# Attention of layers 0 and 3 on one Trainium2 core: projection pieces and outputs issued in halves over two slots, evictions one slot later, turned softmax sums carried by the copies of turned heads

## The chip, the cores and the metric

The kernel runs on one core of a Trainium2 chip. The core has TensorE (PE, matrix products into PSUM), VectorE (DVE), ScalarE (ACT), GpSimd (POOL) and SyncE (SP, transfers). Each works off its own instructions in order; they meet only at semaphores. The metric is the device time of the whole program in microseconds (us), median of several runs.

## The reference, cut to what matters

The program is four layers; each adds an attention and a feed-forward part to the residual `x`. The change touches only the attention of layer 0 and of layer 3, which compute the same thing: 8 batches of 256 tokens, 16 heads of 16 channels, causal softmax.

```python
Q = (X @ Wq.T + bq).reshape(B, S, H, d_head) * scale
K = (X @ Wk.T + bk).reshape(B, S, H, d_head) * scale
V = (X @ Wv.T + bv).reshape(B, S, H, d_head)
scores = jnp.einsum('bqhd,bkhd->bhqk', Q, K)
scores = jnp.where(causal[None, None], scores, -jnp.inf)
attn = jax.nn.softmax(scores.astype(jnp.float32), axis=-1).astype(X.dtype)
out = jnp.einsum('bhqk,bkhd->bqhd', attn, V).reshape(B, S, D)
return out @ Wo.T + bo
...
x = x + _L0_attn_ref(xn, ...) + _L0_ffn_ref(xn, ...)
```

## The kernel before

`program` runs the layers one behind the other. `attention_small` is called twice, as `a0` and `a3`, with nothing else running beside it but GpSimd's sends of token rows for the experts (`send`, four for every eight heads) and, in layer 0, the load of the experts' weights. The next stage begins when all engines have left the block.

Work goes by **slots**, one for each of the NH = 128 (batch, head) pairs, after a lead of 13 slots. Every engine runs the same loop over `SLOTS_ALL`, and in each slot issues what falls due; so the order on each engine is written by hand through the slot numbers. Four heads make a **quad** (QD = 4), eight a **half batch** `hb` (HC = 8, one of the two 128-channel halves of a batch), two batches a **chunk** (32 slots). All is float32.

What a head passes through:

- **Scores** (PE, L1399 and L1403): in slots 3, 7, 11, ... PE makes the scores of the next quad, four heads at a time, one into each of the four `ring` banks. It waits until DVE has read the quad before (`max_ready`).
- **Maxima** (DVE, `maxima`, L1547): in each slot DVE reads one `ring` bank in two instructions (128 and 256 columns, since the causal upper part is not computed), adds the mask and leaves the row's scaled minimum in `nmax`; each writes an accumulator, a row of its own in the trace.
- **Exponentials** (ACT, `exps`, L1493): two activations a head, with the sums in `rsum`.
- **Turns** (PE, `turn`, L1410): three transposes into one of two banks `ppT`, even heads in `ppT0`, odd in `ppT1`; then the **copy** to `pT` in SBUF, 384 columns wide, by ACT for even heads (L1501) and by DVE for odd ones (L1560).
- **Probabilities times values** (PE, `values`, L1441), a quad at a time into `pv`.
- **Sums**: once per half batch DVE inverts `rsum` (`inverse`), GpSimd spreads the inverses over 16 channels (`rwide`), PE turns that (`turn_gain`, L1420) into the bank `pj`, DVE copies it to `gain` (L1565) and multiplies `pv` by it (`weigh`, L1572) into `oT`.
- **Output** (PE, `output`, L1451): once per batch four matrix products into all 512 columns of `pj`; DVE adds them to `x` (`add_out`, L1578).

The projections run ahead of the heads: a chunk has four **pieces** (`piece`, L1371), q and k for each of two channel halves, each two products of 512 columns into `pj`. A q piece is evicted by DVE (`keep_queries`, L1519); a k piece by ACT into `ke` (L1482) and behind that by DVE into `ko` (L1526). Once per half batch PE projects the values into `pj` (L1382) and DVE evicts them (`copy_values`, L1538).

All eight PSUM banks are taken: four `ring`, two `ppT`, one `pv`, one `pj`. So pieces, value projections, turned sums and outputs share `pj`, and each waits in `bank_free` until the one before is evicted. Each eviction stands, on ACT and DVE, in the same slot in which PE makes the thing; ACT even puts it ahead of that slot's exponentials:

```python
AT = (-13, -10, -5, -1)
# ACT, in each slot
i = piece_at(slot)
if i is not None and PIECES[i][2]:
    keep_even(i)
if 0 <= slot + 3 < NH:
    exps(slot + 3)
if 0 <= slot < NH and slot % 2 == 0:
    copy_p(slot)
```

Of the kernel before, what the change touches and what calls it, by code (L numbers as in the profile page):

```python
# [9 lines left out]
ALU = mybir.AluOpType  # L10
# [7 lines left out]
P = 128  # L18
D = 256
# [1235 lines left out]
def attention_small(nc, name, const, xT, w, scale, send, resident=()):  # L1255
# [4 lines left out]
    LEAD = 13  # L1260
# [3 lines left out]
    with ExitStack() as ctx:  # L1264
# [10 lines left out]
        gain = [sp.sb(f"gain{i}", [P, SEQ]) for i in range(2)]  # L1275
        pT = [sp.sb(f"pT{i}", [P, SC]) for i in range(NPT)]
# [18 lines left out]
        gain_done = sp.sem("gain_done")  # L1295
        gain_ready = sp.sem("gain_ready")
# [10 lines left out]
        AT = (-13, -10, -5, -1)  # L1307
# [6 lines left out]
        def piece_at(slot):  # L1314

            for i, at in enumerate(AT):
                c, left = divmod(slot - at, 2 * HS)
                if left == 0 and 0 <= c < NC:
                    return 4 * c + i
            return None  # L1320
# [11 lines left out]
        SLOTS_ALL = range(-LEAD, NH + 6)  # L1332

        with nc.Block() as block:
# [6 lines left out]
            def _(pool):  # L1341
# [4 lines left out]
                for hb in range(NB * KD):  # L1346
                    pool.wait_ge(rinv_ready, hb + 1)
                    after(pool, gain_done, hb - 1)
# [6 lines left out]
            def _(pe):  # L1355
                sent = {"q": 0, "k": 0, "values": 0, "gain": 0, "out": 0}

                def bank_free():
# [4 lines left out]
                    after(pe, gain_ready, sent["gain"])  # L1363
                    after(pe, added, sent["out"])

                def piece(i):
                    c, k_out, n = PIECES[i]
                    bank_free()
                    sent["qk"[n]] += 1
                    for k in range(KD):  # L1370
                        last = nc.tensor.matmul(pj[:, :], w[("wq", "wk")[n]][:, k, k_out * P:(k_out + 1) * P],  # L1371
                                                xT[:, k, c * CHUNK:(c + 1) * CHUNK], start=(k == 0), stop=(k == KD - 1))
                    last.then_inc(piece_done, 1)
# [32 lines left out]
                def turn(H):  # L1406
                    pe.wait_ge(exp_ready, H + 1)
                    after(pe, odd_copied if H % 2 else even_copied, H // 2)
                    for i in range(3):
                        last = nc.tensor.transpose(ppT[H % 2][:, i * P:(i + 1) * P], s[:, H % RING, i * P:(i + 1) * P],  # L1410
                                                   ident[:, :])
                    last.then_inc(turned, 1)

                def turn_gain(hb):

                    pe.wait_ge(rwide_ready, hb + 1)
                    bank_free()
                    sent["gain"] += 1
                    for t in range(QT):
                        last = nc.tensor.transpose(pj[:, t * P:(t + 1) * P],  # L1420
                                                   rwide[hb % 2][:, t, :, :].rearrange("p h d -> p (h d)"), ident[:, :])
# [1114 lines left out]
```

## Time and profile before

| | us |
|---|---|
| Median of 3 runs | 2564.33 |
| Lowest, highest run | 2555.06, 2567.75 |
| The profiled execution's own time | 2558.43 |
| Its span, first to last instruction | 2556.6 |
| PE busy in the span | 1982.5 (78%) |
| DVE busy | 1349.8 (53%) |
| ACT busy | 1244.1 (49%) |
| POOL busy | 727.5 (28%) |

Busy time is the time in which an engine has an instruction in work; a busy PE is not PE at its peak, since products are pipelined. The two attention stages are found by their lines: layer 0 from its first piece at 82.96 us to its last add, 309.50, and layer 3 from 2141.95 to 2367.23. All other stages are the same code in both kernels.

In the rows further down PEld is PE's weight load, which the trace lists apart; a matrix product in float32 stands there as two instructions. "[1.54 <-PE a_pj L1451]" says that the engine was idle for 1.54 us ahead of the row, and that PE's instruction of line 1451 on tile `pj` ended the wait.

### The profile page before, as it was taken

The numbers are of one execution on the slowest core, as the hardware profiler recorded it, in microseconds if no ns is written. First come the engines' busy times: TensorE is split into PE (matmuls) and PEld (weight loads), VectorE is DVE, ScalarE is ACT, GpSimd is POOL, SyncE is SP. The second block draws the span as 40 slices with busy tenths as digits, with TensorE's granted clock in tenths as the row PEclk, the third lists the DMA queues.
The fourth block names the chain that finished last, engine by engine and source line by source line (L and its number), as shares of the span: only waits on it lengthen the run. The fifth ranks groups of instructions, "written<-read, shape, count | busy, mean of one in ns | idle before, by whom it ended". The sixth has DMA issues, their size and how long they took to land. (4 is left out here: it accounts for less than half of the span.)

```text
span 2556.6 us, 39869 instructions
## 1 busy us (share of the span) xinstructions
PE 1982.5 (78%) x11558; PEld 1547.8 (61%) x11560; DVE 1349.8 (53%) x4416; ACT 1244.1 (49%) x3968; POOL 727.5 (28%) x571
## 2 busy tenths in 40 slices
PE   3577799988379999999998996475999234878687
PEld 3355466655258777877786875364788122555565
DVE  3666522234558777877785225455333446666134
ACT  1467533331366777677775212175477112767121
POOL 0233300027254434443441001171000622323045
PEclk9999999998589999999999997587999656999888
DMA  6411123334200000000000110250255320000644
GB/s 261 173 37 40 51 89 92 96 100 121 91 1 1 1 1 1 1 1 1 1 1 16 43 50 9 103 227 25 79 160 153 99 63 5 24 6 3 206 149 131
DMA packets 96051, 173.42 MB, mean 68 GB/s; under 512 B 18074, under 2 KB 73695, under 8 KB 94192
## 3 DMA queue, kind: packets, MB, share of 16 engines
q1 hardware_dynamic: 77424, 126.99, 14.7%
q0 software_dynamic: 18432, 44.05, 5.5%
q8 instruction: 96, 1.57, 0.3%
q14 instruction: 99, 0.81, 0.1%
HBM read 112.27 MB, written 65.01 MB: 69 GB/s over the span
## 5 line engine op out<-in xcount | busy, mean ns | idle before, releaser
L1493 ACT ACTIVATE a_s<-a_s,a_nmax 128x128 f32<-128x128 f32 (+1 forms) x512 | 225.8, 445 | 45.1 <-DVE a_nmax L1547 44.8
L950 POOL DMA_INDIRECT f_yg<-y,l_slot x128 | 126.9, 991 | 375.0 <-issue 358.3
L702 DVE TENSOR_TENSOR e_hid<-e_gate,e_pG 128x128 f32<-128x128 f32 (+1 forms) x192 | 59.3, 309 | 241.6 <-ACT e_gate L677 241.6
L2259 DVE SCALAR_TENSOR_TENSOR a_s<-a_s,a_rinv,a_g 128x128 f32<-128x128 f32 (+1 forms) x256 | 168.5, 700 | 4.5
L1547 DVE CUSTOM_DVE_ANT_0 a_s<-a_ring,all_cmask 128x128 f32<-128x128 f32 (+1 forms) x512 | 155.9, 349 | 25.3 <-PE a_ring L1403 25.2
L989 ACT ACTIVATE f_gate<-f_pg 128x512 f32<-128x512 f32 x60 | 35.9, 598 | 225.2 <-PE f_pg L868 225.2
L2240 DVE CUSTOM_DVE_ANT_0 a_s<-a_pS,all_cmask 128x128 f32<-128x128 f32 (+1 forms) x256 | 81.0, 353 | 121.4 <-PE a_pS L2041 121.4
L1410 PE MATMUL a_ppT<-all_ident,a_s 128*128 128x128 f32 x768 | 126.6, 285 | 20.2 <-DVE a_pT L1560 13.0
L284 POOL DMA_INDIRECT xg<-late_xn,l_slot_d x128 | 126.5, 988 | 38.2 <-issue 38.2
L591 POOL DMA_INDIRECT e_yg<-y,l_slot x64 | 60.8, 950 | 266.9 <-SPq L565 247.0
L2070 PE MATMUL a_pout<-a1w_wo,a_oT 128*128 128x256 f32 x512 | 132.0, 380 | 2.6 <-ACT a_oT L2176 2.0
L1968 POOL TENSOR_TENSOR a_src<-a_qk,a1w_cos 128x1280 f32<-128x1280 f32 x32 | 93.2, 2913 | 125.8 <-PE a_pt L2030 125.8
L1410 PEld LDWEIGHTS a_ppT<-all_ident,a_s 128*128 128x128 f32 x768 | 86.2, 143 | 70.6 <-issue 54.4
L1961 POOL TENSOR_TENSOR a_rsin<-a_qk,a1w_sin 128x640 f32<-128x640 f32 x32 | 49.9, 1558 | 266.1 <-ACT a_qk L2137 266.1
L1051 DVE TENSOR_TENSOR f_hid<-f_gate,f_pu 128x512 f32<-128x512 f32 x60 | 41.2, 687 | 159.6 <-PE f_pu L868 121.8
L2146 ACT ACTIVATE a_e<-a_qk,a_top 128x128 f32<-128x128 f32 x320 | 123.5, 390 | 0.0
L625 PE MATMUL e_pG<-l_wres,e_xgT 128*128 (+1 forms) x448 | 120.1, 391 | 1.9 <-ACT e_xgT L670 1.9
L894 PE MATMUL f_pout<-f_w,f_hid 128*128 128x256 f32 x480 | 113.9, 390 | 8.3 <-DVE f_hid L1051 8.3
L2030 PE MATMUL a_pt<-all_ident,a_src 128*128 128x128 f32 x640 | 99.4, 279 | 26.1 <-ACT a_tt L2157 23.4
L2165 ACT ACTIVATE a_s<-a_s,a_nmax 128x128 f32<-128x128 f32 (+1 forms) x256 | 113.4, 448 | 0.1
L625 PE MATMUL e_pG<-l0e_wres,e_xgT 128*128 x320 | 110.1, 467 | 0.0
L894 PEld LDWEIGHTS f_pout<-f_w,f_hid 128*128 128x128 f32 x480 | 93.4, 195 | 24.0 <-DVE f_hid L1051 9.9
(342 smaller groups left out, 5589.9 us busy)
## 6 DMA issues: line engine op xcount, KB each, us to landing
e_xs<-xg SPq DMA_DIRECT2D x176, 128.0 KB, 2.2
y<-e_ys SPq DMA_DIRECT2D x176, 128.0 KB, 1.7
l_wres<-in_L_resident SPq DMA_DIRECT2D x3, 4224.0 KB, 26.0
xg<-blank_zeros SPq DMA_DIRECT2D x4, 3072.0 KB, 20.2
s_w<-in_L_bank SPq DMA_DIRECT2D x32, 384.0 KB, 4.0
l0e_wres<-in_L_resident SPq DMA_DIRECT2D x4, 2432.0 KB, 16.8
f_w<-in_L_bank SPq DMA_DIRECT2D x16, 448.0 KB, 3.3
f_w<-in_L_shared SPq DMA_DIRECT2D x14, 448.0 KB, 3.9
```

Of the source, the lines that this page charges most:

```text
L284: nc.gpsimd.indirect_dma_start(out=xg[:, :], out_offset=bass.IndirectOffsetOnAxis(ap=slot_d[:, t, j:j + 1], axis=0), in_=xn[:, t, :], in_o ...
L625: last = nc.tensor.matmul(pG[n % 2][:, 0:2 * I], xgT[n % 2][:, k, :], weights(n, k * 2 * I, (k + 1) * 2 * I), start=(k == 0), stop=(k == K ...
L894: last = nc.tensor.matmul(pout[t // 2][:, t % 2, :], hid[g][:, j * P:(j + 1) * P], w2, start=False, stop=False, skip_group_check=True)
L950: nc.gpsimd.indirect_dma_start(out=yg[i % GR][:, :], out_offset=None, in_=y, in_offset=bass.IndirectOffsetOnAxis(ap=slot[:, t, j:j + 1], a ...
L1410: last = nc.tensor.transpose(ppT[H % 2][:, i * P:(i + 1) * P], s[:, H % RING, i * P:(i + 1) * P], ident[:, :])
L1493: last = nc.scalar.activation(s[:, r, lo_:hi_], s[:, r, lo_:hi_], ACT.Exp, scale=-1.0, bias=nmax[:, r, t:t + 1], accum_out=rsum[hb % 2][:, ...
L1547: last = nc.vector.tensor_tensor_reduce(s[:, r, lo_:hi_], ring[H % QD][:, lo_:hi_], const["cmask"][:, lo_:hi_], op0=ALU.add, scale=-scale, ...
L2030: last = nc.tensor.transpose(pt[:, c * P:(c + 1) * P], src[:, kind, t, h, :], ident[:, :])
L2070: last = nc.tensor.matmul(pout[:, t, :], oT[H % 2][:, t * P:(t + 1) * P], wo[:, n % HKV * GQ + h, :], start=(h == 0 and t == 0), stop=(h = ...
L2146: last = nc.scalar.activation(e[:, t, h, :], qk[:, t, h, :], ACT.Exp, bias=top[:, at:at + 1], accum_out=total[:, at:at + 1])
L2165: last = nc.scalar.activation(s[j][:, lo:hi], s[j][:, lo:hi], ACT.Exp, scale=-1.0, bias=nmax[j][:, t:t + 1], accum_out=rsum[j][:, t:t + 1])
L2259: last = nc.vector.scalar_tensor_tensor(out=s[j][:, lo:hi], in0=s[j][:, lo:hi], scalar=rinv[j][:, t:t + 1], in1=g[H % 2][:, lo:hi], op0=AL ...
```

## The change

- **Pieces in halves.** The two products of a piece lie two slots apart (slots 0 and 2, 10 and 12, 16 and 18, 26 and 28 of a chunk, for the next chunk); between them `pj` holds the half sum. The first chunk's four pieces are whole, in slots -11, -9, -4 and -3; the lead is 11.
- **Outputs in halves**, by the two halves of a batch's tokens: slots 4 and 8 of a batch's successor, 256 columns of `pj` each, with an add of its own one slot later.
- **Evictions one slot behind.** A piece is evicted in the slot after its last product, on ACT behind the exponentials and the copy. Value projections move one slot later on PE, and their eviction one slot behind that.
- **Even and odd change places.** DVE now copies even heads and ACT odd ones.
- **Turned sums ride along.** The sums of a half batch are turned in the first two slots of the next one, as a fourth transpose into columns 384 to 512 of `ppT`, and the copy of that head takes all 512 columns to `pT`. `turn_gain`, `copy_gain` and the `gain` tiles go; `weigh` multiplies by `pT[0]` and `pT[1]`, in two instructions, and waits for both copies.

The core of the diff (index changes and dropped declarations left out):

```diff
-    LEAD = 13
+    LEAD = 11
...
-        pT = [sp.sb(f"pT{i}", [P, SC]) for i in range(NPT)]
+        pT = [sp.sb(f"pT{i}", [P, 512]) for i in range(NPT)]
...
-        AT = (-13, -10, -5, -1)
+        FIRST = (-11, -9, -4, -3)
+        AT = (0, 10, 16, 26)
...
+        def part_at(slot):
+
+            for i in range(4):
+                if slot == FIRST[i]:
+                    return i, (0, 1)
+            c, left = divmod(slot, 2 * HS)
             for i, at in enumerate(AT):
+                if left in (at, at + 2) and 0 <= c < NC - 1:
+                    return 4 * (c + 1) + i, ((left - at) // 2,)
+            return None, ()
+
+        def done_at(slot):
+
+            i, parts = part_at(slot)
+            return i if KD - 1 in parts else None
...
+        def copied(H):
+
+            return SC if H >= NH else 0, 512 if H >= HC and H % HC < QT else SC
...
                 def turn(H):
-                    pe.wait_ge(exp_ready, H + 1)
+
+                    hb, t = divmod(H - HC, HC)
+                    if H < NH:
+                        pe.wait_ge(exp_ready, H + 1)
                     after(pe, odd_copied if H % 2 else even_copied, H // 2)
...
+                    if hb >= 0 and t < QT:
+                        pe.wait_ge(rwide_ready, hb + 1)
+                        last = nc.tensor.transpose(ppT[H % 2][:, SC:512],
+                                                   rwide[hb % 2][:, t, :, :].rearrange("p h d -> p (h d)"), ident[:, :])
                     last.then_inc(turned, 1)
...
-                    hb = half_at(slot, -3)
+                    hb = half_at(slot, -2)
                     if hb is not None:
                         project_values(hb)
...
-                    b = batch_at(slot, HS + 2)
-                    if b is not None:
-                        output(b)
+                    for t in range(QT):
+                        b = batch_at(slot, HS + 4 + 4 * t)
+                        if b is not None:
+                            output(b, t)
...
                 for slot in SLOTS_ALL:
-                    i = piece_at(slot)
+                    if 0 <= slot + 3 < NH:
+                        exps(slot + 3)
+                    if 0 <= slot < NH + QT and slot % 2:
+                        copy_p(slot)
+                    i = done_at(slot - 1)
                     if i is not None and PIECES[i][2]:
                         keep_even(i)
-                    if 0 <= slot + 3 < NH:
-                        exps(slot + 3)
-                    if 0 <= slot < NH and slot % 2 == 0:
-                        copy_p(slot)
...
                 def weigh(hb):
+
                     b, c = divmod(hb, KD)
-                    dve.wait_ge(gain_ready, hb + 1)
+                    dve.wait_ge(odd_copied, HC // 2 * (hb + 1) + 1)
+                    dve.wait_ge(even_copied, HC // 2 * (hb + 1) + 1)
                     dve.wait_ge(quad_done, 2 * (hb + 1))
...
+                    for t in range(QT):
+                        last = nc.vector.tensor_tensor(oT[b % 2][:, c, t * P:(t + 1) * P], pv[:, c, t * P:(t + 1) * P],
+                                                       pT[t][:, SC:512], ALU.mult)
+                    last.then_inc(o_ready, 1)
...
-                    i = piece_at(slot)
+                    if 0 <= slot < NH + QT and slot % 2 == 0:
+                        copy_p(slot)
+                    i = done_at(slot - 1)
                     if i is not None:
                         (keep_odd if PIECES[i][2] else keep_queries)(i)
```

What that does to the order on PE around a k piece. Before, slots 21 (from the value projection) to 23; `ppT` rows are turns, the `awk` row is the piece, whole, and `ring` the scores of slot 23:

```order
L1382 MATMUL a_pj<-l_awv,l_xT 128x128 x4
L1441 MATMUL a_pv<-a_pT,a_v 32x256 x4
L1441 MATMUL a_pv<-a_pT,a_v 32x128 x4
L1410 MATMUL a_ppT<-all_ident,a_s 128x128 x3
L1371 MATMUL a_pj<-l_xT,l_awk 128x512 x2
L1410 MATMUL a_ppT<-all_ident,a_s 128x128 x3
L1399 MATMUL a_ring<-a_ko,a_q 128x128 x4
L1403 MATMUL a_ring<-a_ko,a_q 128x256 x4
```

Changed, slots 10 to 13 (line numbers of the changed kernel), the two products of the piece with turns and the scores of slot 11 between them:

```order
L1425 MATMUL a_ppT<-all_ident,a_s 128x128 x3
L1381 MATMUL a_pj<-l_xT,l_awk 128x512
L1425 MATMUL a_ppT<-all_ident,a_s 128x128 x3
L1411 MATMUL a_ring<-a_ke,a_q 128x128 x4
L1415 MATMUL a_ring<-a_ke,a_q 128x256 x4
L1425 MATMUL a_ppT<-all_ident,a_s 128x128 x3
L1381 MATMUL a_pj<-l_xT,l_awk 128x512
L1425 MATMUL a_ppT<-all_ident,a_s 128x128 x3
L1450 MATMUL a_pv<-a_pT,a_v 32x256 x4
```

Before, a turn and the scores stand right behind the whole piece; now each half has one turn behind it, the scores lie between the halves, and the second half is followed by the products with the values.

The order on DVE around the eviction of that piece (`a_ko`). The ISA rows are the maxima. Before, from the copy of slot 21 to that of slot 23:

```order
L1560 COPY a_pT<-a_ppT 128x384
L1538 TENSOR_TENSOR a_v<-a_pj,l_abv 128x2x4x16 x2
L1547 ISA a_s,a_nmax<-a_ring,all_cmask 128x128
L1547 ISA a_nmax 128x1
L1547 ISA a_s,a_nmax<-a_ring,all_cmask 128x256
L1547 ISA a_nmax 128x1
L1526 TENSOR_SCALAR a_ko<-a_pj,l_apar,l_abk 128x512
L1547 ISA a_s,a_nmax<-a_ring,all_cmask 128x128
L1547 ISA a_nmax 128x1
L1547 ISA a_s,a_nmax<-a_ring,all_cmask 128x256
L1547 ISA a_nmax 128x1
L1560 COPY a_pT<-a_ppT 128x384
```

Changed, from the copy of slot 12 to that of slot 14:

```order
L1571 COPY a_pT<-a_ppT 128x384
L1564 RECIPROCAL a_rinv<-a_rsum 128x16
L1556 ISA a_s,a_nmax<-a_ring,all_cmask 128x128
L1556 ISA a_nmax 128x1
L1556 ISA a_s,a_nmax<-a_ring,all_cmask 128x256
L1556 ISA a_nmax 128x1
L1535 TENSOR_SCALAR a_ko<-a_pj,l_apar,l_abk 128x512
L1556 ISA a_s,a_nmax<-a_ring,all_cmask 128x128
L1556 ISA a_nmax 128x1
L1556 ISA a_s,a_nmax<-a_ring,all_cmask 128x256
L1556 ISA a_nmax 128x1
L1571 COPY a_pT<-a_ppT 128x384
```

Before, the eviction stood in the slot of the piece, one head's maxima ahead of the scores that wait for them; now it is one slot behind the piece's second half, with the inverse and a head's maxima ahead of it and two heads' maxima and a copy of an even head between it and the next scores.

## Rows read from the trace of the kernel before

**Rows 1.** Windows, layer 0: stretch, its us, busy (count) by engine, PEclk, DMA, GB/s.

```profile
97.00:309.00 212.00, 168.47 (x1662) 112.42 (x1662) 138.42 (x670) 146.71 (x583) 68.88 (x80) 0.98 0.16 61
```

**Rows 2.** Waits of PE, 97 to 309: us in total, times, longest us.

```profile
PE a_ring L1399 <- DVE a_nmax L1547: 25.7, 31, 2.0
```

**Rows 3.** Timeline, two quads without extras: start, us, engine, line, operation, [idle <-releaser].

```profile
170.02 0.55 DVE L1560 COPY a_pT<-a_ppT 128x384 f32<-128x384 f32 x1
...
170.49 0.42 DVE L1572 TENSOR_TENSOR a_oT<-a_pv,a_gain 128x256 f32<-128x256 f32 x1
...
171.93 0.09 DVE L1547 DVE_READ_ACCUMULATOR2_ANT a_nmax<- 128x1 f32 x1
...
172.13 0.34 PEld L1399 LDWEIGHTS a_ring<-a_ke,a_q 32*128 32x128 f32 x8 [1.12 <-issue]
...
173.03 0.64 PEld L1410 LDWEIGHTS a_ppT<-all_ident,a_s 128*128 128x128 f32 x6 [0.33 <-issue]
...
173.09 0.29 DVE L1547 CUSTOM_DVE_ANT_0 a_s<-a_ring,all_cmask 128x128 f32<-128x128 f32 x1 [0.60 <-PE a_ring L1403]
...
173.63 0.97 PEld L1382 LDWEIGHTS a_pj<-l_awv,l_xT 128*128 128x128 f32 x8
...
173.65 0.25 DVE L1555 RECIPROCAL a_rinv<-a_rsum 128x16 f32<-128x16 f32 x1
...
173.81 0.23 DVE L1547 CUSTOM_DVE_ANT_0 a_s<-a_ring,all_cmask 128x128 f32<-128x128 f32 x1
...
174.72 0.59 PEld L1441 LDWEIGHTS a_pv<-a_pT,a_v 128*32 128x32 f32 x16
...
174.83 0.49 DVE L1538 TENSOR_TENSOR a_v<-a_pj,l_abv 128x128 f32<-128x128 f32 x2
...
175.51 0.64 PEld L1410 LDWEIGHTS a_ppT<-all_ident,a_s 128*128 128x128 f32 x6 [0.20 <-issue]
...
176.10 0.49 ACT L1501 ACTIVATE a_pT<-a_ppT 128x384 f32<-128x384 f32 x1 [0.25 <-PE a_ppT L1410]
...
176.54 0.34 PEld L1399 LDWEIGHTS a_ring<-a_ko,a_q 32*128 32x128 f32 x8 [0.40 <-issue]
```

**Rows 4.** Timeline, slots 50 and 51: a whole output, its add, the next scores.

```profile
180.07 1.59 PEld L1451 LDWEIGHTS a_pj<-l_awo,a_oT 128*128 128x128 f32 x8 [0.51 <-DVE a_oT L1572]
...
181.90 0.49 PE L1410 MATMUL a_ppT<-all_ident,a_s 128*128 128x128 f32 x3
182.10 0.69 DVE L1578 TENSOR_TENSOR all_x<-all_x,a_pj 128x512 f32<-128x512 f32 x1 [1.54 <-PE a_pj L1451]
...
183.46 0.34 PEld L1399 LDWEIGHTS a_ring<-a_ke,a_q 32*128 32x128 f32 x8 [1.31 <-issue]
```

**Rows 5.** Timeline, slots 54 and 55: piece k, its two evictions, the next scores.

```profile
190.26 1.88 PE L1371 MATMUL a_pj<-l_xT,l_awk 128*128 128x512 f32 x4
...
192.18 0.78 ACT L1482 ACTIVATE a_ke<-a_pj,l_abk,l_apar 128x512 f32<-128x512 f32 x1 [3.01 <-PE a_pj L1371]
...
192.99 0.81 DVE L1526 TENSOR_SCALAR a_ko<-a_pj,l_apar,l_abk 128x512 f32<-128x512 f32 x1 [2.76 <-ACT a_ke L1482]
...
194.47 0.34 PEld L1399 LDWEIGHTS a_ring<-a_ko,a_q 32*128 32x128 f32 x8 [2.24 <-issue]
```

**Rows 6.** Timeline: scores of slot 3, last scores, last add; layer 0, then 3.

```profile
107.90 0.34 PEld L1399 LDWEIGHTS a_ring<-a_ke,a_q 32*128 32x128 f32 x8 [0.77 <-issue]
...
297.87 0.34 PEld L1399 LDWEIGHTS a_ring<-a_ko,a_q 32*128 32x128 f32 x8 [0.39 <-issue]
...
309.50 0.69 DVE L1578 TENSOR_TENSOR all_x<-all_x,a_pj 128x512 f32<-128x512 f32 x1 [2.09 <-PE a_pj L1451]
...
2165.45 0.52 PEld L1399 LDWEIGHTS a_ring<-a_ke,a_q 32*128 32x128 f32 x8 [0.33 <-issue]
...
2355.59 0.34 PEld L1399 LDWEIGHTS a_ring<-a_ko,a_q 32*128 32x128 f32 x8 [0.40 <-issue]
...
2367.23 0.69 DVE L1578 TENSOR_TENSOR all_x<-all_x,a_pj 128x512 f32<-128x512 f32 x1 [2.09 <-PE a_pj L1451]
```

More of the change, by code:

```diff
@@ L1294, in attention_small @@
         rwide_ready = sp.sem("rwide_ready")
-        gain_done = sp.sem("gain_done")
-        gain_ready = sp.sem("gain_ready")
         turned = sp.sem("turned")
@@ L1347, in _ @@
                     pool.wait_ge(rinv_ready, hb + 1)
-                    after(pool, gain_done, hb - 1)
+                    after(pool, turned, HC * hb - 6 if hb > 1 else 0)
                     nc.gpsimd.tensor_copy(rwide[hb % 2][:, :, :, :], rinv[hb % 2][:, :, :].unsqueeze(3)
@@ L1355, in _ @@
             def _(pe):
-                sent = {"q": 0, "k": 0, "values": 0, "gain": 0, "out": 0}
+                sent = {"q": 0, "k": 0, "values": 0, "out": 0}
                 def bank_free():
@@ L1362, in bank_free, with piece @@
                     after(pe, v_ready, sent["values"])
-                    after(pe, gain_ready, sent["gain"])
                     after(pe, added, sent["out"])
-                def piece(i):
+                def piece(i, parts):
                     c, k_out, n = PIECES[i]
-                    bank_free()
-                    sent["qk"[n]] += 1
-                    for k in range(KD):
+                    if parts[0] == 0:
+                        bank_free()
+                        sent["qk"[n]] += 1
+                    for k in parts:
                         last = nc.tensor.matmul(pj[:, :], w[("wq", "wk")[n]][:, k, k_out * P:(k_out + 1) * P],
-                                                xT[:, k, c * CHUNK:(c + 1) * CHUNK], start=(k == 0), stop=(k == KD - 1))
-                    last.then_inc(piece_done, 1)
+                                                xT[:, k, c * CHUNK:(c + 1) * CHUNK], start=(k == 0), stop=(k == KD - 1),
+                                                skip_group_check=True)
+                    if parts[-1] == KD - 1:
+                        last.then_inc(piece_done, 1)
                 def project_values(hb):
@@ L1443, in values, with output @@
                     last.then_inc(quad_done, 1)
-                def output(b):
+                def output(b, t):
                     pe.wait_ge(o_ready, KD * (b + 1))
@@ L1448, in output @@
                     sent["out"] += 1
-                    for t in range(QT):
-                        for k in range(KD):
-                            last = nc.tensor.matmul(pj[:, t * D:(t + 1) * D], oT[b % 2][:, k, t * P:(t + 1) * P],
-                                                    w["wo"][:, k, :], start=(k == 0), stop=(k == KD - 1))
+                    for k in range(KD):
+                        last = nc.tensor.matmul(pj[:, 0:D], oT[b % 2][:, k, t * P:(t + 1) * P], w["wo"][:, k, :],
+                                                start=(k == 0), stop=(k == KD - 1))
                     last.then_inc(out_done, 1)
@@ L1456, in _ @@
                 for slot in SLOTS_ALL:
-                    if 0 <= slot < NH:
+                    if 0 <= slot < NH + QT:
                         turn(slot)
@@ L1460, in _ @@
                         scores((slot + 5) // QD)
-                    i = piece_at(slot)
+                    i, parts = part_at(slot)
                     if i is not None:
-                        piece(i)
-                    hb = half_at(slot, -3)
+                        piece(i, parts)
+                    hb = half_at(slot, -2)
                     if hb is not None:
```

65 lines of the change are left out of this document (20 added, 45 removed).

## The prediction

> **What bounds the kernel now.** I read the page first: the slices show PE, DVE and ACT all partly idle where the two attention stages lie, and the chain of waits reaches back over the last few per cent of the span only, so it says nothing on them. Next the busy time of one stretch in each stage [rows 1]: in 212.00 us of layer 0, PE is busy 168.47, ACT 146.71, DVE 138.42. No engine is full, so the stage is paced by hand-overs. The list of PE's waits names the place [rows 2]: each of the 31 score quads of that stretch (four heads, one in each `ring` bank) waited for DVE's `a_nmax`. That is a loop: PE fills the four banks, DVE takes the maxima of one head a slot, and only behind the fourth may PE fill them again. Whatever stands in DVE's queue between the first and the fourth maxima lengthens the loop, and so the stage. So I use the starts of the score loads (L1399, PEld) as the stage's clock.
>
> The clock ticks 4.41 us where the quad has nothing extra (172.13 to 176.54) [rows 3], 6.92 where DVE waits 1.54 for a whole output (176.54 to 183.46) [rows 3, 4], and 11.01 where two pieces are evicted in the quad (183.46 to 194.47) [rows 4, 5]. In the last, ACT stands 3.01 us for piece k, doing no exponential, and DVE 2.76 for ACT, doing no maxima [rows 5]. From the scores of slot 3 to the last ones, 29 quads, layer 0 takes 297.87 - 107.90 = 189.97 us and layer 3 takes 2355.59 - 2165.45 = 190.14 [rows 6]: 6.55 a quad, 2.1 over a free one. That is what the change can win.
>
> **Steps for laying out a quad** (start to start, all at the full clock, [rows 3] unless named). From a score load: next turn on PE 0.90, first maximum 0.96. A head's two maxima 0.56; the last head ends 0.65 after its start, and the next score load follows 0.11 later (172.02 to 172.13). Copy of a turned head 0.47. Inverse 0.16. Turn 0.30 (two in 0.60), with a turned sum 0.40; a turn may be copied 0.59 after it starts (175.51 to 176.10). Value projection 1.09, probabilities times values 0.79. A 128x256 multiplication 0.42; two of 128x128 0.49 (the `a_v` row). A whole output holds PE 1.83 [rows 4], so a half 0.92; a whole piece runs 1.88 [rows 5], half 0.94; I use 0.92 for both. Half-evictions not in the trace: the add of a half output, 128x256, I take at 0.42 (ends: half of the whole add's 0.69 [rows 4], and 0.49). The copy widened from 384 to 512 columns: between 0.47 and 0.89 (0.47 plus a whole 128x256 instruction); I take 0.60, a quarter of it for 128 more columns, near the low end since only columns are added to an instruction that runs anyway.
>
> Check on the kernel before: the free quad, laid out so, is 0.96 + 0.56 + 0.16 + 0.56 + 0.47 + 0.49 + 0.56 + 0.65 + 0.11 = 4.52, measured 4.41. The layout is 0.11 long per quad; I take that off below.
>
> **The change, quad by quad.** DVE now copies the even heads, so two copies lie inside each loop where one did (the other stood behind the fourth maxima, under the 0.96 in which PE makes scores). That is a loss. Evictions stand one slot behind PE, which is the gain.
> - Slots 4 to 7 of each 8. DVE: first maximum 0.96, done 1.52, copy 1.99, inverse 2.15, maxima 2.71, half-output add 3.13, maxima 3.69. The next copy needs turn 6, and PE reaches that late: scores 0.90, turn 1.20, half output or half piece 2.12, turn 2.42, values 3.21, so copy from 3.80 to 4.27; last maxima 4.92; score load **5.03**. Without a half job on PE: **4.50**.
> - Slots 0 to 3. First maxima done 1.52, wide copy 2.12, maxima 2.68, half-output add 3.10, maxima 3.66. PE: scores 0.90, turn 1.30, half job 2.22, turn 2.62, values 3.41, so the copy starts at 4.00, ends 4.47; the multiplication by the sums, now two, 4.96; last maxima 5.61; score load **5.72**. Without a half job in slot 0: **4.96**. A q piece is evicted in slot 3, behind the fourth maxima: one 512-wide DVE instruction like the k piece's 0.81 [rows 5], under the 0.96 in which DVE has no scores; it costs nothing.
> - Slots 12 to 15 and 28 to 31, where a k piece is evicted in slot 13 or 29. PE ends the second half at 2.12 and turn 13 starts; ACT copies that head from 2.71 to about 3.2, then evicts (0.78 [rows 5]) to 3.97; DVE evicts its part (0.81) to 4.78; maxima 5.34, copy 5.81, last maxima 6.46, score load **6.57**. PE's value projection waits for the single bank `pj` until 4.84, done 5.93, turn 6.23: in time.
>
> The turned sums no longer need a turn in `pj`, a bank wait and a DVE copy of their own; they cost PE 0.10 in two turns, ACT and DVE one wider copy each. ACT's bubbles go with the pieces: its four heads' exponentials and two copies fit a free quad of 4.41 us now, so they are hidden in one of 5 to 6.6. GpSimd's sends follow the inverse, four per eight heads, hidden at this pace.
>
> Here a rule of the Trainium skill speaks against the change. The rows: one 128x256 multiplication 0.42, two of 128x128 0.49 together [rows 3]. The page "VectorE: DVE Perf Modes", section "The TRN2 errata", says that every instruction pays a fixed latency, so that many small tiles pay it again and again; its figure for PSUM sources gives, as an estimate, 0.125 us for each split, against 0.07 by the rows: under 1 us more in a stage.
>
> Sum of the 29 quads from slot 3. First 32 slots: 4.50 + 4.96 + 6.57 + 5.72 + 5.03 + 5.72 + 6.57 = 39.07 (no output yet). Next two sets of 32: 4 x 5.72 + 2 x 5.03 + 2 x 6.57 = 46.08 each. Last 24 slots, without pieces: 4.96 + 5.03 + 5.72 + 4.50 + 4.96 + 5.03 = 30.20. Together 161.43, less 29 x 0.11 = 158.2, against 190.0: 31.8 us for a stage, 63.6 for both. Stage end: before, 12.3 us from the last scores to the end of the last add (309.50 + 0.69) [rows 6]; now the second output half waits for the first one's add in the one bank, 0.3 to 0.8 more; I take 0.5, twice. Stage start: the same four blocks and the value projection share `pj` ahead of the first turns, in another order: I take 0, between 2 lost and 3 won (one k bubble [rows 5]). Net 62.6 us. The profiled run, 2558.43 us, would go to 2495.8. The median shown, 2564.33, lies 5.9 higher; on it the time is **2502**.
>
> **Rivals.** (1) *PE sets the pace*: DVE runs ahead of PE's turns wherever it can, and only PE's own work counts. That is 0.90 + 4 turns + 2 jobs + values, 4.90 to 4.93 a full quad, 29 quads less five jobs of 0.92: 138 us, 52 saved per stage, 2460. For it: PE is the busiest engine [rows 1]. Against: the loop through DVE is longer than PE's work in every quad that I laid out. (2) *The bubble stays*: the k eviction runs PE, ACT, DVE in a chain through one bank, with maxima queued behind it on DVE and the value projection behind it on PE. If ACT gets to it as late as now, its six quads cost 11.01 [rows 5], not 6.57: 27 us back per stage, 2555, and with half of that 2528. For it: single bank, same chain. Against: PE has finished the piece when ACT arrives, as the order shows, and no q eviction lies in that quad. This is also how the change would fail to do what it says. (3) *Slower, through ACT*: DVE's multiplication now waits for the sums in ACT's copy of head 9 of the next eight, and it stands in front of the fourth maxima. By the layout that copy ends near 3.5 and is wanted at 4.47, so it has 1 us of slack. Each us beyond that lengthens 15 loops a stage; all is lost when the copy is 31.8 / 15 + 1 = 3.1 us late, and at 4 us late the time is 2564 + 2 x (15 x 3 - 31.8) = 2591. Against: ACT is idle for 65 of 212 us now [rows 1].
>
> **How the numbers follow.** Forecast 0.68; (1) 0.12; (2) 0.13, about half of it below a gain of 0.5%; (3) 0.07. The range goes from near (1), 2466, to past the half of (2), 2538. Faster by over 0.5% (12.8 us, about what a measurement of this kernel can tell from no change) 0.87, within 0.06, slower 0.07.
>
> **What would show it.** Score loads 4.4 to 5.7 us apart where no k piece is evicted and about 6.5 where one is; no quad near 11. ACT waiting for pieces a few tenths, not 3 us; PE still waiting for `a_nmax` at nearly all quads, most in slots 3, 11, 19 and so on, behind the multiplication. The last scores of layer 0 near 266. The forecast is wrong if PE does not wait there (then 1), if ACT or DVE stand for a k piece over 2 us (then 2), or if DVE's multiplication waits for ACT (then 3).

## The result and the profile after

The changed kernel takes **2503.83 us** (median of 4 runs, 2497.17 to 2506.14), the kernel before 2563.05 in the same session. The ratio is 0.9762, with a 95% interval of 0.9745 to 0.9778. The prediction was 2502. The profiled run of after has a span of 2504.3 us and a time of 2506.14.

What answers to [rows 1] is this stretch of layer 0: stretch, its us, then busy time and count of PE, PEld, DVE, ACT and POOL, then granted clock, DMA share, GB/s.

```profile
97.00:279.00 182.00, 161.87 (x1661) 108.80 (x1659) 136.37 (x672) 150.74 (x576) 67.71 (x79) 0.99 0.19 72
```

The same work now lies in 182 us instead of 212: PE is busy for 89% of it (79% before). Its busy time is 6.6 us lower and DVE's 2.1 lower, ACT's 4.0 higher; the larger part of the gain, 23.4 of 30 us, is idle time of PE. The waits of the same stretch (what waited for what, us in total, times, longest us):

```profile
PE a_ring L1411 <- DVE a_nmax L1556: 10.6, 22, 1.4
...
DVE a_ko L1535 <- ACT a_ke L1488: 9.2, 7, 2.3
...
ACT a_s L1499 <- DVE a_nmax L1556: 18.9, 35, 1.7
...
ACT a_ke L1488 <- PE a_pj L1381: 2.3, 1, 2.3
```

The wait of [rows 2] was 25.7 us at 31 quads; it is 10.6 at 22. The 3.01 us that ACT stood for a k piece [rows 5] occurs no more in the loop: ACT waited for one piece only, 2.3 us, in the lead. DVE still stands for ACT at each k piece: (9.2 - 2.3) / 6 = 1.15 us, 1.14 in the row below.

One row of quads, where the chain of [rows 3 to 5] stood before (columns: start us, duration us, engine, line, operation, out<-in, shapes; in brackets the idle time before and its releaser):

```profile
174.75 0.34 PEld L1411 LDWEIGHTS a_ring<-a_ke,a_q 32*128 32x128 f32 x8 [0.71 <-issue]
...
179.91 0.34 PEld L1411 LDWEIGHTS a_ring<-a_ko,a_q 32*128 32x128 f32 x8 [0.28 <-issue]
...
181.51 0.69 DVE L1571 COPY a_pT<-a_ppT 128x512 f32<-128x512 f32 x1
...
182.11 0.28 DVE L1556 CUSTOM_DVE_ANT_0 a_s<-a_ring,all_cmask 128x128 f32<-128x128 f32 x1
...
182.66 0.42 DVE L1588 TENSOR_TENSOR all_x<-all_x,a_pj 128x256 f32<-128x256 f32 x1
...
182.81 0.60 ACT L1510 ACTIVATE a_pT<-a_ppT 128x512 f32<-128x512 f32 x1 [0.27 <-PE a_ppT L1429]
...
183.00 0.28 DVE L1556 CUSTOM_DVE_ANT_0 a_s<-a_ring,all_cmask 128x128 f32<-128x128 f32 x1
...
184.07 0.56 DVE L1571 COPY a_pT<-a_ppT 128x384 f32<-128x384 f32 x1 [0.44 <-PE a_ppT L1425]
...
184.55 0.48 DVE L1581 TENSOR_TENSOR a_oT<-a_pv,a_pT 128x128 f32<-128x128 f32 x2
...
184.94 0.28 DVE L1556 CUSTOM_DVE_ANT_0 a_s<-a_ring,all_cmask 128x128 f32<-128x128 f32 x1
...
185.69 0.34 PEld L1411 LDWEIGHTS a_ring<-a_ke,a_q 32*128 32x128 f32 x8 [0.71 <-issue]
...
188.75 0.77 ACT L1488 ACTIVATE a_ke<-a_pj,l_abk,l_apar 128x512 f32<-128x512 f32 x1
...
189.56 0.81 DVE L1535 TENSOR_SCALAR a_ko<-a_pj,l_apar,l_abk 128x512 f32<-128x512 f32 x1 [1.14 <-ACT a_ke L1488]
...
190.47 1.13 PE L1394 MATMUL a_pj<-l_awv,l_xT 128*128 128x128 f32 x8 [0.88 <-issue]
...
192.05 0.34 PEld L1411 LDWEIGHTS a_ring<-a_ko,a_q 32*128 32x128 f32 x8 [0.37 <-issue]
```

Three kinds of quad can be read off: slots 4 to 7 of each eight ("late"), 174.75 to 179.91, 5.16 us; slots 0 to 3 ("early"), 179.91 to 185.69, 5.78; and one with a k piece, 185.69 to 192.05, 6.36. Before, the worst was 11.01 [rows 5]. The length of the stage, for layer 0 and layer 3: the scores of slot 3, the last scores, the last add of an output.

```profile
107.11 0.34 PEld L1411 LDWEIGHTS a_ring<-a_ke,a_q 32*128 32x128 f32 x8 [0.31 <-issue]
...
268.58 0.34 PEld L1411 LDWEIGHTS a_ring<-a_ko,a_q 32*128 32x128 f32 x8 [0.28 <-issue]
...
281.80 0.42 DVE L1588 TENSOR_TENSOR all_x<-all_x,a_pj 128x256 f32<-128x256 f32 x1 [1.28 <-PE a_pj L1459]
...
2134.49 0.34 PEld L1411 LDWEIGHTS a_ring<-a_ke,a_q 32*128 32x128 f32 x8 [0.31 <-issue]
...
2295.97 0.34 PEld L1411 LDWEIGHTS a_ring<-a_ko,a_q 32*128 32x128 f32 x8 [0.28 <-issue]
...
2309.20 0.42 DVE L1588 TENSOR_TENSOR all_x<-all_x,a_pj 128x256 f32<-128x256 f32 x1 [1.28 <-PE a_pj L1459]
```

From slot 3 to the last scores, 29 quads, it is 161.47 and 161.48 us, against 189.97 and 190.14 [rows 6]: **28.5 and 28.7 us** a stage. Some 1.4 us of that is the TensorE clock: in the kernel before, one quad of each layer takes 6.12 and 6.14 us instead of 4.70, at a granted clock of 0.72 (last section), while after's 29 quads ran at 1.00. The figure repeats to 0.1 us between the two layers in nearly every kernel below, so it is the measure by which the experiments are read; the whole time carries a few us more of scatter from elsewhere.

### The profile page after: what moved, and what is told of

It reads as the page before. It is cut to its first block and busy times, and to the rows that moved or that the text cites. A ratio compares the mean times of both kernels' runs of the same rounds, so it can differ in the third digit from the quotient of the medians.

```text
span 2504.3 us, 39829 instructions
## 1 busy us (share of the span) xinstructions
PE 1978.5 (79%) x11560; PEld 1547.7 (62%) x11560; DVE 1347.0 (54%) x4434; ACT 1255.2 (50%) x3970; POOL 728.5 (29%) x571
## 5 line engine op out<-in xcount | busy, mean ns | idle before, releaser
L2038 PE MATMUL a_pt<-all_ident,a_src 128*128 128x128 f32 x640 | 99.3, 279 | 26.1 <-ACT a_tt L2165 23.4
```

The costliest lines, as they stand in the source:

```text
L2038: last = nc.tensor.transpose(pt[:, c * P:(c + 1) * P], src[:, kind, t, h, :], ident[:, :])
```

## Experiments

Each is the changed kernel with the edit shown, except where the kernel before is named. "29 quads" is the time from the scores of slot 3 to the last scores, layer 0. Kernels of different sessions are set side by side by their ratio to the kernel before, which ran with each.

| kernel | 29 quads, us | median, us | ratio to before (95%) |
|---|---|---|---|
| before | 189.97 | 2563.05 | 1 |
| after | 161.47 | 2503.83 | 0.9762 (0.9745 to 0.9778) |
| a1: odd heads copied by DVE | 152.70 | 2484.77 | 0.9697 (0.9665 to 0.9728) |
| a2: multiplication one slot later | 155.94 | 2489.78 | 0.9717 (0.9683 to 0.9751) |
| a3: DVE evicts a k piece first | 157.60 | 2496.85 | 0.9750 (0.9720 to 0.9781) |
| b1: a1, a2 and a3 together | 155.11 | 2492.57 | 0.9725 (0.9694 to 0.9756) |
| a4: whole pieces | 163.77 | 2505.88 | 0.9786 (0.9763 to 0.9809) |
| a5: eviction in the piece's slot | 166.46 | 2514.11 | 0.9808 (0.9788 to 0.9828) |
| a6: both of a4 and a5 | 171.60 | 2520.40 | 0.9814 (0.9794 to 0.9833) |
| a7: a6, eviction ahead of the slot's work | 183.23 | 2548.73 | 0.9954 (0.9938 to 0.9970) |
| c1: whole outputs | 162.37 | 2500.59 | 0.9760 (0.9742 to 0.9778) |
| e2: before, evictions late | 181.79 | 2540.94 | 0.9903 (0.9885 to 0.9921) |
| d1: a1, ACT's eviction early | 150.35 | 2481.64 | 0.9672 (0.9651 to 0.9693) |
| d2: d1 with whole outputs | 151.40 | 2477.92 | 0.9656 (0.9631 to 0.9681) |

The theory is the prediction's: the loop of PE's scores, DVE's maxima and PE again sets the pace, and what stands in it on DVE is the price. Its rivals: PE alone sets the pace; or the gain comes from one part of the change (the halves) and not from the place of the evictions.

### Which copy stands in the loop (a1)

```diff
 # ACT
-    if 0 <= slot < NH + QT and slot % 2:
+    if 0 <= slot < NH + QT and slot % 2 == 0:
 # DVE
-    if 0 <= slot < NH + QT and slot % 2 == 0:
+    if 0 <= slot < NH + QT and slot % 2:
```

> One part of the change undone: DVE copies the turned odd heads again and ACT the even ones, so one of DVE's two copies of a quad stands behind the fourth maxima, under the 0.96 us in which PE makes scores. Loop theory (the score loop through DVE's maxima sets the slots 0 to 3 of each eight): those quads shrink from 5.78 to about 5.54 us and the quads with a k piece from 6.37 to about 5.7; the quads of slots 4 to 7, where PE no longer waits for the maxima, stay at 5.16. Sum about 7 us a stage, 14 us in all: about 2490 against 2504. Rival (PE alone sets the pace, the side on which a copy stands is worth nothing): no quad moves, 2504.

The stage shortens by 8.8 us, more than expected. The early quads go from 5.78 to 5.24 where a q piece is made and to 5.53 otherwise, the k quads from 6.36 to 5.84; the late ones do not shrink but grow (5.16 to 5.31). So the swap of sides, which the change made together with the halves, was a loss. PE's waits in the stretch 97 to 279:

```profile
PE a_ring L1411 <- DVE a_nmax L1556: 3.2, 4, 1.1
```

From 10.6 us at 22 quads to 3.2 at 4: the loop through DVE is no longer what paces most quads. What does shows on PE in an early quad with a q piece:

```profile
162.04 0.50 PE L1411 MATMUL a_ring<-a_ko,a_q 32*128 32x128 f32 x8
162.37 0.61 PE L1415 MATMUL a_ring<-a_ko,a_q 32*128 32x256 f32 x8
162.91 0.55 PE L1425 MATMUL a_ppT<-all_ident,a_s 128*128 128x128 f32 x3
...
163.40 1.05 PE L1381 MATMUL a_pj<-l_xT,l_awq 128*128 128x512 f32 x2
164.29 0.49 PE L1425 MATMUL a_ppT<-all_ident,a_s 128*128 128x128 f32 x3
...
164.82 0.86 PE L1450 MATMUL a_pv<-a_pT,a_v 128*32 128x256 f32 x16
165.61 0.55 PE L1425 MATMUL a_ppT<-all_ident,a_s 128*128 128x128 f32 x3
165.99 1.02 PE L1381 MATMUL a_pj<-l_xT,l_awq 128*128 128x512 f32 x2
166.85 0.49 PE L1425 MATMUL a_ppT<-all_ident,a_s 128*128 128x128 f32 x3
167.27 0.50 PE L1411 MATMUL a_ring<-a_ke,a_q 32*128 32x128 f32 x8
```

No row has idle time in brackets: PE works through from 162.04 to 167.27. That is PE's floor, 5.23 us for a full early quad.

### The multiplication behind the fourth maxima (a2)

```diff
-    hb = half_at(slot, 10)
+    hb = half_at(slot, 11)
     if hb is not None:
         weigh(hb)
```

> The change with one thing moved: the multiplication by the sums stands one slot later on DVE, behind the fourth maxima. Loop theory: the 15 quads of a stage in which its 0.48 us stand ahead of the fourth maxima shrink by about 0.4 each, 5.78 to 5.4, and the light ones 4.92 to 4.5: some 5.5 us a stage, 11 us in all, about 2493. PE theory: nothing moves, 2504. Third way: the output half on PE, one slot behind, begins to wait for the multiplication and takes part of it back.

5.5 us a stage, as expected: full early quads 5.38 instead of 5.78, light ones 4.52 instead of 4.92, k quads (6.36) and late quads (5.16) as they were. What stands on DVE ahead of the fourth maxima is paid for in full: the two multiplications, a row of 0.48 us, take 0.39 from their start to that of the maxima behind them (184.55 to 184.94 in after). What stands behind the fourth maxima is free, as long as PE is not the floor.

### Who evicts a k piece first (a3), and all three together (b1)

```diff
 # PE, bank_free
-    after(pe, ko_ready, sent["k"])
+    after(pe, ke_ready, sent["k"])
 # ACT, keep_even
-    act.wait_ge(piece_done, i + 1)
+    act.wait_ge(ko_ready, KD * c + k + 1)
 # DVE, keep_odd
-    dve.wait_ge(ke_ready, KD * c + k + 1)
+    dve.wait_ge(piece_done, i + 1)
```

> The change with the order of the two evictions of a k piece swapped: DVE evicts its part first, ACT behind it. If DVE's wait for ACT (1.14 us of wait ahead of the eviction of 0.81 us) is what makes a k quad 6.37 us where its like without a piece has 5.16, the six k quads of a stage shrink by 0.3 to 0.6 us: 2 to 3.5 us a stage, 4 to 7 in all, about 2498. If the 0.81 us of the eviction itself and PE's wait for the bank make it, nothing moves, or ACT's late second eviction holds PE's value projection and it is some us slower.

> All three together: odd heads copied by DVE, the multiplication behind the fourth maxima, DVE first at a k piece. Loop theory with PE as the floor: nearly every full quad comes to PE's own 5.1 to 5.2 us, 29 quads in about 150 us instead of 161.5; 23 us in all, about 2481, and PE waits for the maxima at few quads only. If the three do not add up, because they relieve the same wait, it lies near the best of the three, about 2490.

Alone, the edit takes the k quads from 6.36 to 5.75, 3.9 us a stage: in after DVE is at the piece before ACT (its rows above: idle 1.14 ahead of the eviction), so it should go first. Together with the other two the stage is 155.1, **worse than the swap alone** (152.7). Three rows of a k quad of b1 and one of a late quad tell why:

```profile
164.83 0.80 DVE L1535 TENSOR_SCALAR a_ko<-a_pj,l_apar,l_abk 128x512 f32<-128x512 f32 x1
...
165.66 0.78 ACT L1488 ACTIVATE a_ke<-a_pj,l_abk,l_apar 128x512 f32<-128x512 f32 x1 [1.14 <-DVE a_ko L1535]
...
166.54 1.13 PE L1394 MATMUL a_pj<-l_awv,l_xT 128*128 128x128 f32 x8 [0.96 <-issue]
...
174.93 1.13 PE L1459 MATMUL a_pj<-l_awo,a_oT 128*128 128x256 f32 x4 [0.36 <-DVE a_oT L1581]
```

With the copies swapped it is ACT that comes free first, and now ACT stands 1.14 us for DVE, and PE 0.96 for the bank: the k quad is 6.22, not 5.84. And the multiplication, moved back, is late for the output half: PE waits 0.36 for `a_oT`, and the late quads take 5.69 instead of 5.31. Each of the two edits relieved DVE's loop; once PE is the floor, they only make PE wait. In these runs, which engine should go first at the shared bank is not a property of the pair but of who comes free first.

### The parts of the change undone (a4, a5, a6, a7, c1)

Whole pieces (a4), eviction in the slot of the piece (a5), both (a6), and both with the eviction ahead of that slot's exponentials and copy, as before (a7):

```diff
 # a4, a6, a7: part_at
-    if left in (at, at + 2) and 0 <= c < NC - 1:
-        return 4 * (c + 1) + i, ((left - at) // 2,)
+    if left == at + 2 and 0 <= c < NC - 1:
+        return 4 * (c + 1) + i, (0, 1)
 # a5, a6, a7: ACT and DVE
-    i = done_at(slot - 1)
+    i = done_at(slot)
 # a7: ACT; DVE likewise ahead of its copy
+    i = done_at(slot)
+    if i is not None and PIECES[i][2]:
+        keep_even(i)
     if 0 <= slot + 3 < NH:
         exps(slot + 3)
     if 0 <= slot < NH + QT and slot % 2:
         copy_p(slot)
-    i = done_at(slot)
-    if i is not None and PIECES[i][2]:
-        keep_even(i)
```

> The change with its halved pieces undone: both products of a piece stand on PE in the second of the two slots (2, 12, 18, 28 of each 32); the eviction stays one slot behind. Loop theory: in a q quad the copy of head 2 no longer waits for half a piece, so 5.78 us becomes PE's own 5.2 or so; in a k quad turn 13 stands behind 0.92 us more, so 6.37 becomes up to 7.3. Six of each: about 2 us a stage slower, 2508 in all: the halving is worth next to nothing. Theory that the halves make the gain: every quad with a piece grows by 0.9, 11 us a stage, about 2526.

> The change with its one-slot delay undone: a piece is evicted in the slot of its second half (halves and all else as in the change). Loop theory: the eviction of a q piece then stands on DVE ahead of the fourth maxima, with a wait for the second half in front of it: the six q quads grow from 5.78 to about 6.9 us; the k quads stay near 6.37, as DVE still waits for ACT there. About 6.6 us a stage, 13 in all: 2517. If the delay is not what brought the gain: within 3 us of 2504.

> Whole pieces, evicted in their own slot, but behind that slot's exponentials and copy on ACT and DVE, where the change put them. It stands between two kernels already measured: whole pieces evicted a slot later (163.8 us for 29 quads) and whole pieces evicted in their slot, ahead of the exponentials and the copy (183 to 185 us). If the two single steps add up (whole 2.3, same slot 5.0 us a stage), 169 us a stage and about 2516 to 2520; if the place in the queue is not what counts, 180 us and more, about 2545.

> All that the change did to the pieces undone but for their places: whole pieces, evicted in their own slot, and ahead of that slot's exponentials and copy on ACT and DVE as the kernel before had it; the turned sums still ride, outputs are still halved. Loop theory: DVE and ACT stand for the whole piece again, 1.9 us and the evictions, as the pieces of before did: q quads near 7.2 us, k quads near 8.2, some 19 us a stage back, about 2542. If the pieces' places apart from each other and the riding sums made most of the gain: about 2515.

The halving alone is worth 2.3 us a stage (a4; the medians of a4 and after are not told apart by their intervals): the q quads even shrink, 5.78 to 5.23, since no half piece stands ahead of turn 2, and the k quads grow to 7.22. The delay by one slot alone is worth 5.0 (a5): the five q quads of the stretch go from 5.78 to 6.83, because the eviction and its wait now stand ahead of the fourth maxima; the k quads stay at 6.32. Both together cost 10.1 (a6), 2.8 more than the sum.

The largest single step is the place in the queue: a7 differs from a6 only in that, and costs 11.6 us more in layer 0 and 13.2 in layer 3, for two reasons, of which the smaller is the wait. ACT stands for each k piece again, 3.3 us on average (two rows of its waits, 110 to 300):

```profile
ACT a_ke L1488 <- PE a_pj L1381: 19.8, 6, 3.4
ACT a_s L1499 <- DVE a_nmax L1556: 16.6, 26, 1.4
```

That makes k and q quads 0.46 us longer each (7.64, 7.29), 5 us a stage. The rest, 1.63 us each, appears in the late quads that follow q quads, 6.80 instead of 5.17, and there it is not a wait at all but the TensorE clock. Two stretches ahead of such a quad and in it, then the same two around the last one of the stage (columns as above; the column with 1.00 or 0.54 is the granted clock):

```profile
182.80:184.80 2.00, 0.00 (x0) 0.02 (x1) 1.86 (x8) 0.59 (x2) 0.00 (x0) 1.00 0.02 4
184.80:188.50 3.70, 3.69 (x23) 2.67 (x24) 1.86 (x10) 1.87 (x8) 0.40 (x1) 0.54 0.01 2
...
237.76:239.78 2.02, 0.04 (x1) 0.00 (x0) 1.90 (x8) 0.57 (x2) 0.00 (x0) 1.00 0.00 0
239.78:243.50 3.72, 3.69 (x45) 2.70 (x46) 2.66 (x15) 2.93 (x12) 1.10 (x2) 1.00 0.03 7
```

PE idles 2.02 us, waiting for `a_nmax`. Four times in layer 0 it then runs some 3.7 us at about half its clock (0.54, the level of 1.2 GHz for nearly all of it) and does half as many products in that time; the fifth time, after the same wait, the clock stays at 1.00 and the quad takes 5.17. In layer 3 all five fall. Without the falls (5 x 1.63 = 8.2 in layer 3) a7 would be 5 us a stage slower than a6, as much as the delay alone is worth.

Whole outputs (c1):

```diff
-    for t in range(QT):
-        b = batch_at(slot, HS + 4 + 4 * t)
-        if b is not None:
-            output(b, t)
+    b = batch_at(slot, HS + 4)
+    if b is not None:
+        output(b)
```

(with one add of 128x512 in the next slot).

> The change with its halved outputs undone: both halves of an output on PE in slot 4 of its 16, one add of 128x512 in slot 5. Loop theory: the quad with the output grows from 5.16 to about 6.1 to 6.4 us (turn 6 and its copy 0.92 later, the add 0.27 longer), the quad that had the second half shrinks from 5.78 by 0.4 to 0.8: 2 to 6 us a stage slower, and the end of the stage about 1.3 us shorter, since no second half waits for an add: 2 to 9 us in all, about 2509. If an output costs as in the kernel before, 2.5 us over a free quad: about 2530.

The late quads grow from 5.16 to 6.03, the early ones that had the second half shrink from 5.78 to 4.92: 0.9 us a stage more in the loop, where 2 to 6 were expected. What the end of the stage gains, its last add tells (in after the last add ends 281.80 + 0.42 - 268.58 = 13.64 us behind the last scores):

```profile
278.03 0.69 DVE L1589 TENSOR_TENSOR all_x<-all_x,a_pj 128x512 f32<-128x512 f32 x1 [2.09 <-PE a_pj L1460]
```

Here it ends 278.03 + 0.69 - 266.05 = 12.67 us behind them, 0.97 earlier. The sum is nothing: the ratio is 0.9760, as after's. The halving of the outputs brought no time.

### One part done alone on the kernel before (e2)

```diff
 # before.py, ACT; DVE likewise behind its copy
-    i = piece_at(slot)
-    if i is not None and PIECES[i][2]:
-        keep_even(i)
     if 0 <= slot + 3 < NH:
         exps(slot + 3)
     if 0 <= slot < NH and slot % 2 == 0:
         copy_p(slot)
+    i = piece_at(slot - 1)
+    if i is not None and PIECES[i][2]:
+        keep_even(i)
```

> The kernel before with one part of the change alone: its whole pieces, at their old places, are evicted one slot later and behind that slot's exponentials and copy; sums and outputs as before. Theory that the moment of the eviction is what the change won by: some 15 to 20 of the 28 us a stage, about 2525. Theory that the eviction can move only because the turned sums left the one bank: PE then waits for the bank at the turned sums and the value projections, and the gain is under 8 us a stage, 2547 or more.

8.2 us a stage, 2540.94: neither number, but close to the second theory. The first k piece of a chunk gains what the theory says (its quad 8.13 instead of 11.01); the second loses (11.12 instead of 10.69), because the turned sums wait for the same bank:

```profile
154.88 0.81 DVE L1526 TENSOR_SCALAR a_ko<-a_pj,l_apar,l_abk 128x512 f32<-128x512 f32 x1 [2.84 <-ACT a_ke L1482]
...
155.89 0.41 PE L1420 MATMUL a_pj<-all_ident,a_rwide 128*128 128x128 f32 x2 [2.25 <-issue]
```

PE stands 2.25 us in front of the turned sums, since `pj` holds the k piece until DVE's eviction, begun at 154.88, ends. So e2 points to the riding sums, which save little work by themselves, as what made room to move the evictions; a kernel with the riding sums alone was not tried, so their own share is not shown.

### A version that beats both (d1, d2)

From what went before: the copies swapped (a1), ACT first at the k piece, and, since ACT copies nothing in that slot now, its eviction ahead of the slot's exponentials (d1); then whole outputs as in c1 (d2).

```diff
 # a1, ACT
+    i = done_at(slot - 1)
+    if i is not None and PIECES[i][2]:
+        keep_even(i)
     if 0 <= slot + 3 < NH:
         exps(slot + 3)
     if 0 <= slot < NH + QT and slot % 2 == 0:
         copy_p(slot)
-    i = done_at(slot - 1)
-    if i is not None and PIECES[i][2]:
-        keep_even(i)
```

> The swap of the two copies (DVE the odd heads, ACT the even ones), and ACT's part of a k piece ahead of that slot's exponentials, where ACT has nothing else. With the swap alone a k quad takes 5.84 us, of which PE waits 0.56 for the bank ahead of the value projection. If ACT's later eviction makes that wait, the k quads come to about 5.5: 2 us a stage, about 2481. If ACT only waits for the piece there and its exponentials come late: the same as the swap alone, 2485, or some us slower.

> The last one with whole outputs. Where PE's own work sets the pace, the place of an output half in the row is worth nothing, and what remains is the end of the stage, 1.3 us shorter each: about 2478. If DVE's loop still counts in the output quads (6.03 us in the change with whole outputs, against 5.16), about 2490.

Both times are as expected: k quads 5.45 and a stage of 150.35 for d1; d2 loses 1.05 us in the loop, where nothing was expected, and wins 1.31 at the end (12.67 against 13.98). The two medians, 2481.64 and 2477.92, are not told apart by their intervals. Both are faster than after by about 1%. PE's row for the maxima in d2, 110 to 270, and its stretch of layer 0:

```profile
PE a_ring L1411 <- DVE a_nmax L1556: 2.6, 3, 0.9
```

```profile
97.00:270.00 173.00, 163.57 (x1660) 109.53 (x1660) 136.69 (x670) 147.47 (x580) 67.83 (x79) 0.99 0.20 75
```

PE is busy for 95% of the stretch: now PE is the bound, and most of what is left to win lies in its own work.

## Why the prediction was right, point by point

**The bound.** Right: the stage is paced by the score loop [rows 2, 3], and the sum made from quads came out. a2 and a5 show it directly: 0.39 us of multiplications put behind the fourth maxima shortened the quad by 0.40, and a q eviction of 0.75 us, with the wait for its piece, put ahead of them lengthened it by 1.05. One sign was wrong: PE was to wait for `a_nmax` at nearly all quads, and it waits at 22 of 31, not at the late ones.

**The quads.** Laid out, then measured: late 5.03, measured 5.16; late without a half job 4.50, 4.42; early 5.72, 5.78; early without one 4.96, 4.92; k quad 6.57, 6.36. With 7, 2, 11, 3 and 6 of them, the laid sum was 161.43, the measured one 161.47. The parts err by up to 0.21 and cancel: the k quads gave back 1.3 us, the early and late ones took 1.6.

**The term that was mis-sized** is the correction: 0.11 us a quad, found on the free quad of before [rows 3], taken off all 29, 3.2 us a stage. Only the five quads without a job on PE came out shorter than laid, by 0.04 to 0.08. In a late quad PE, not DVE's loop, sets the end (no wait for `a_nmax` there): PE takes 5.16 us, where its steps were laid at 4.90. In a full early quad two errors nearly cancel. PE's turns are longer than laid, so the last copy begins 4.16 us behind the score load (184.07), laid at 4.00. Against that, two steps of DVE were laid at the length of a row, not from start to start: the half add is 0.34 (182.66 to 183.00), laid at 0.42, and the multiplications 0.39, laid at 0.49. The gain in the loop was 28.5 and 28.7 us, not 31.8.

**Durations taken for what the trace did not show.** The row of a half output's add, taken 0.42, is 0.42. The wide copy, taken 0.60 as a step, is 0.60 from start to start on DVE (181.51 to 182.11); its rows are 0.69 on DVE and 0.60 on ACT. The row of the two multiplications, taken 0.49, is 0.48. The Trainium skill, page "VectorE: DVE Perf Modes", section "The TRN2 errata", gave, as an estimate, 0.125 us for such a split; the rows of after make it 0.06 (0.48 for two against 0.42 for one of the same width), so the trace decides for the smaller.

**The loss that was named and not priced.** The prediction called the second copy inside the loop a loss; a1 puts the price on the swap, 8.8 us a stage. It was in the layout, so the sum was right without it.

**The eviction of a q piece at no cost.** Right: the full early quads are 5.78 with and without one; in its own slot the eviction has no cover, and the quad is 6.83 (a5).

**The end of the stage.** Expected 0.3 to 0.8 longer, 0.5 taken; it is 1.3 longer (13.64 us from the last scores to the end of the last add, against 12.32 before [rows 6]). c1 gives 0.97 of it to the second half, which waits for the add of the first. **The start**, taken 0: from the first scores to those of slot 3, 14.40 in both layers against 15.46 and 14.04 before; it varied between 12.9 and 17.2 over the kernels, in part by the clock. A stretch of after's start and the same of c1's, both behind a wait of PE of 1.81 us:

```profile
101.28:105.00 3.72, 3.72 (x23) 1.92 (x23) 2.61 (x14) 1.36 (x6) 0.00 (x0) 0.55 0.98 415
```

```profile
99.37:103.68 4.31, 4.12 (x33) 2.49 (x33) 3.84 (x21) 3.02 (x14) 0.00 (x0) 1.00 1.00 426
```

The quad that begins there takes 5.83 us in both of after's layers, at a granted clock of 0.71, and 4.31 in c1's layer 0 at 1.00. So nothing is read from the start about the order of work.

**The sum.** From the first scores to the end of the last add, the stages are 28.2 and 27.0 us shorter, 55.2 in all, where 62.6 was predicted: 6.4 lost by the correction, 1.6 at the ends, 0.7 won at the starts. The spans of the two profiled runs differ by 52.3; the 2.9 between lie in code that is the same (3.4 us shorter between the two attentions, 6.0 longer behind the second: 194.7 against 188.7, and 188.9 in d1, which has the same code there). The medians differ by 59.2. That the median met the forecast within 2 us is thus better than its working was: the stage gain was 7 us too high, and the scatter of the rest is as large as that.

**The rivals.** (1) PE as the bound was half true: PE does not wait for `a_nmax` in the late quads of after, and after the swap hardly anywhere. What failed in its price is the turn: the four of a full quad were laid at 0.30 or 0.40 each, 1.40 together, and take 1.82 in a1's rows, from the start of each to that of the product behind it (162.91 to 163.40, 164.29 to 164.82, 165.61 to 165.99, 166.85 to 167.27). So PE without a gap needs 5.23 us for an early quad (a1) and 5.16 for a late one (after), not 4.90 to 4.93. At 5.2 for 29 quads, less the five jobs of 0.92, the rival would have said 146 us for the stretch; d1 is at 150.35. (2) The bubble did not stay: in the loop ACT does not stand for a k piece at all, where it stood 3.01 us; what is left is DVE's wait of 1.14 us for ACT. a7 shows that it comes back, 19.8 us for six pieces, when the eviction is put ahead of ACT's exponentials. (3) ACT's wide copy was in time; the multiplication never waited for it in the loop, yet its place ahead of the fourth maxima cost 5.5 us a stage (a2).

**What carried the gain.** Undoing step by step, from 161.5 us: halves and delay together 10.1, the place in the queue 11.6 to 13.2 (5 of it waits, the rest the clock), and the last 5 to 7 us to the kernel before is what the riding sums, the new places of the pieces and of the value projections and the halved outputs brought less the loss by the swap. These were not told apart, except that the outputs' halves are worth nothing. Nor are the steps independent: delay and place together brought 8.2 on the kernel before, where the sums still held the bank (e2).

## What to carry to other kernels

Where engines pass work round a loop, list what stands in each queue inside the loop, and move it to the far side of the last hand-over; it costs nothing there until another engine becomes the floor. So price each such move together with the others: three edits that each gained alone gave less together than the best of them. At a bank that two engines empty, let the one that comes free first go first, and read the trace again after every other move: here the swap of the copies turned the answer round.

## What the runs showed of the hardware

In a7 a wait of 2.02 us on PE was followed by a fall of its clock to about half (0.54 granted over 3.7 us) in four of five places of layer 0 and not in the fifth. The kernel before shows the same mix. It waits 2.03 us for the maxima behind the piece of rows 5, and at that place the stretch behind the wait ran at full clock (a row and a stretch):

```profile
194.50 0.50 PE L1399 MATMUL a_ring<-a_ko,a_q 32*128 32x128 f32 x8 [2.03 <-DVE a_nmax L1547]
```

```profile
194.50:205.00 10.50, 8.47 (x84) 5.47 (x88) 6.76 (x33) 7.50 (x31) 0.60 (x2) 1.00 0.04 14
```

One chunk later, behind the same piece and a wait of the same length, the clock fell, and the quad took 6.12 us instead of 4.70:

```profile
248.78 0.62 PE L1399 MATMUL a_ring<-a_ko,a_q 32*128 32x128 f32 x8 [2.03 <-DVE a_nmax L1547]
```

```profile
248.75:252.45 3.70, 3.67 (x28) 2.55 (x32) 1.89 (x11) 2.81 (x13) 0.00 (x0) 0.54 0.10 35
```

It is one such place of three in each layer. So the length of the wait alone does not tell whether the clock falls; what does was not tried. Where it fell, it cost 1.4 us a quad in the kernel before and 1.63 in a7, nearly as much as the wait, and no list of waits shows it: only the granted clock of a short stretch does.
